# A macaron Mamba block: where ScalarE copies the turned pieces of h, among the steps of softplus

## What was changed

ScalarE copies the first two turned pieces of h behind relu and ahead of e = exp(-|a|), and the third behind exp(dt A) of chunk 5, state 1, ahead of 1 + e. Before, all three stood behind ln(1 + e). TensorE's, VectorE's and GpSimd's programs are the same.

```diff
                     last.then_inc(S["sp_relu"], 1)
+                if k.end:
+                    hidden_piece(k, 0)
+                    hidden_piece(k, 1)
+                if k.prep:
                     act.wait_ge(S["sp_abs"], pr)
                     nc.scalar.activation(sp_exp[:], sp_abs[:], ACT.Exp, scale=-1.0).then_inc(S["sp_exp"], 1)
                 dA(k, 5, 1)
+                if k.end:
+                    hidden_piece(k, 2)
                 if k.prep:
 
                     act.wait_ge(S["sp_exp"], pr)
                     act.wait_ge(S["sp_relu"], pr)
                     nc.scalar.activation(a_ps[:], sp_exp[:], ACT.Identity, bias=1.0).then_inc(S["sp_one"], 1)
                     nc.scalar.activation(sp_ln[:], sp_exp[:], ACT.Ln, bias=1.0).then_inc(S["sp_ln"], 1)
-                if k.end:
-                    for q in range(NF):
-                        hidden_piece(k, q)
```

## The program it belongs to

```python
x = x + 0.5 * ffn(layernorm(x))
x = x + mamba(layernorm(x))
x = x + 0.5 * ffn(layernorm(x))

def ffn(x):                      # 128 -> 352 -> 128
    h = silu(fp4_linear(x, w_gate)) * fp4_linear(x, w_up)
    return fp4_linear(h, w_down)          # h is quantized too

def mamba(x):                    # 256 inner features, 16 states
    xi, z = split(x @ in_proj_w.T)
    xc = silu(causal_conv4(xi))
    dt_raw, B, C = split(xc @ x_proj_w.T)
    dt = softplus(dt_raw @ dt_proj_w.T + dt_proj_b)
    h[t] = exp(dt[t] * A) * h[t-1] + dt[t] * xc[t] * B[t]
    y[t] = sum_n(h[t] * C[t]) + xc[t] * D
    return (y * silu(z)) @ out_proj_w.T
```

## The kernel as it stood

| what | value |
|---|---|
| median of 3 runs | 793.85 us (791.6 to 794.32) |
| profiled execution | 792.98 us, span 791.2 us |
| VectorE busy | 703.1 us (89%), 984 instructions |
| TensorE busy | 585.9 us (74%) |
| GpSimd busy | 564.0 us (71%) |
| ScalarE busy | 540.1 us (68%), 1207 instructions |
| VectorE in 40 slices, tenths | 7432999999999999999999999999999999999632 |
| granted TensorE clock, mean | 0.876 |

### One profiled run, no edit

One profiled execution on the slowest core, in us unless ns is written; L12 is line 12 of the kernel. 1 busy time (PEld: TensorE's weight loads), 2 busy tenths in 40 slices (PEclk: granted clock), 3 DMA queues, 4 the chain that ended last, 5 costly groups with the idle time before them and its releaser, 6 DMA issues. The chain is left out here.

```text
span 791.2 us, 9694 instructions
## 1 busy us (share of the span) xinstructions
PE 585.9 (74%) x3095; PEld 459.3 (58%) x3095; DVE 703.1 (89%) x984; ACT 540.1 (68%) x1207; POOL 564.0 (71%) x382
## 2 busy tenths in 40 slices
PE   2567778777778868687787788586887868776565
PEld 1244566666556747576575667475765756656444
DVE  7432999999999999999999999999999999999632
ACT  3545867777777677867767776778677667784443
POOL 4341778686868777878868697877788796878532
PEclk9678888999988979889998989899899989998876
DMA  3005241423141513333321414133334224340000
GB/s 83 1 7 145 78 167 61 161 88 135 70 151 56 174 53 118 110 110 93 115 88 65 164 55 169 58 110 111 107 90 135 60 78 145 131 143 4 5 9 18
DMA packets 30064, 73.58 MB, mean 93 GB/s; under 512 B 3292, under 2 KB 13629, under 8 KB 30013
## 3 DMA queue, kind: packets, MB, share of 16 engines
q1 hardware_dynamic: 29024, 72.53, 28.5%
q10 hardware_dynamic: 988, 0.43, 0.2%
HBM read 70.33 MB, written 2.62 MB: 92 GB/s over the span
## 5 line engine op out<-in xcount | busy, mean ns | idle before, releaser
L373 POOL TENSOR_TENSOR hC<-hs,BC 128x1024 f32<-128x1024 f32 x128 | 359.9, 2812 | 28.7 <-DVE hs L740 27.6
L740 DVE TENSOR_TENSOR_SCAN hs<-dA_ps,dBx 128x512 f32<-128x512 f32 x176 | 211.2, 1208 | 0.0
L470 ACT ACTIVATE dA_ps<-dt,negA 128x255 f32<-128x255 f32 x352 | 151.7, 468 | 45.0 <-DVE hs L740 44.5
L720 DVE TENSOR_TENSOR dBx<-BC,dtx_ps 128x1024 f32<-128x1024 f32 x128 | 152.8, 1194 | 0.0
L894 PE MATMUL y_ps<-ident,hC 128*128 128x128 f32 x1024 | 139.8, 285 | 14.6 <-POOL hC L373 14.6
L894 PEld LDWEIGHTS y_ps<-ident,hC 128*128 128x128 f32 x1024 | 124.2, 148 | 26.5 <-POOL hC L373 16.9
L740 DVE TENSOR_TENSOR_SCAN hs<-dA_sb,dBx 128x512 f32<-128x512 f32 x80 | 110.0, 1407 | 0.0
L908 PE MATMUL f_ps<-wguT,xqT 128*128 128x352 f32 x64 | 33.5, 614 | 57.2 <-ACT xc L528 56.7
L365 POOL TENSOR_TENSOR x_xn<-x_q,x_sc 128x256 f32<-128x256 f32 (+1 forms) x22 | 18.3, 830 | 77.5 <-DVE x_q L645 77.5
L1032 PE MATMUL f_ps<-wdT,hqT 128*128 128x128 f32 (+1 forms) x384 | 70.4, 334 | 2.3 <-ACT hqT L505 2.3
L954 PE MATMUL a_ps<-nT,inT 128*128 128x256 f32 x256 | 68.7, 429 | 0.0
(11 more groups left out here) (150 smaller groups left out, 1230.4 us busy)
## 6 DMA issues: line engine op xcount, KB each, us to landing
BC<-bc_rows SPq DMA_DIRECT2D x64, 1024.0 KB, 5.9
fx<-in_L_attn_x_dram SPq DMA_DIRECT2D x16, 128.0 KB, 2.1
out_dram<-yo SPq DMA_DIRECT2D x16, 128.0 KB, 1.9
bc_rows<-bc SPq DMA_DIRECT2D x16, 32.0 KB, 1.5
in_raw<-in_L_attn_in_proj_w_dram ACTq DMA_DIRECT2D x1, 256.0 KB
sg<-in_L_ffn_w_down_dram SPq DMA_DIRECT2D x1, 176.0 KB, 3.7
sg<-in_L_ffn_w_gate_dram SPq DMA_DIRECT2D x1, 128.0 KB, 3.4
sg<-in_L_ffn_w_up_dram SPq DMA_DIRECT2D x1, 128.0 KB, 3.8
```

The costliest lines, as they stand in the source:

```text
L373: nc.gpsimd.tensor_tensor(hC[b][:], hs[b][:], C.unsqueeze(2).to_broadcast([P, CN, NH, L]), ALU.mult).then_inc(S["hC_ok"], 1)
L470: last = nc.scalar.activation(dst[:, hh, 1:L], dt[p][:, hh, 1:L], ACT.Exp, scale=negA[:, hh, s:s + 1])
L720: nc.vector.tensor_tensor(dBx[c % 2][:], BC[g][:, 0, at:at + CN, :].unsqueeze(2).to_broadcast([P, CN, NH, L]), dtx_ps[:].unsqueeze(1).to_b ...
L740: nc.vector.tensor_tensor_scan(hs[s][:, j].rearrange(flat), dA.rearrange(flat), dBx[c % 2][:, j].rearrange(flat), 0.0, ALU.mult, ALU.add). ...
```

## A guess before measuring

The prediction took VectorE to bound the kernel through the middle of the run. Some 5 us of its waits for dt won back, less 1 us for new waits for 1 + e, gave 793.9 - 4 = 789.9 us, between 787.2 and 793.0 us.

## Measured

About level: a run takes 0.45% less time than it did.

The kernel with the change takes 789.51 us (median of 11 runs, 788.64 to 791.77) against 793.88 us (11 runs, 791.6 to 794.43): a ratio of 0.9955, 95% interval 0.9944 to 0.9967. The traces compared are of executions that took 792.98 us before (span 791.2) and 788.64 us after (span 786.8). The lines of VectorE, of ScalarE behind relu and of TensorE have moved down by three to six.

The account below looks back on a forecast made before the run.

Parts of the forecast that it names:

- VectorE bounds the kernel: Middle of the run: VectorE is busy 9 tenths or more in 33 of 40 slices; only its waits can go.
- The waits that the change can touch: VectorE's waits: 9.2 us for dt in eight places, one of 2.7 us in the first round; 2.5 us for 1 + e.
- about 1 us of slack: On ScalarE, 1 + e ends at about 439.7, not 438.05; VectorE takes it at 440.76, leaving about 1 us.
- The down projection starts 0.9 us earlier: On TensorE, the projection starts at about 439.6 instead of 440.48 us; dt comes 0.5 to 1 us earlier each round.
- The sums of the chunk ahead of it: TensorE's queue sums a chunk of hC first, about 1.05 us, so the projection can't use all of 1.2 us.
- Eight rounds: Rounds where VectorE waits for dt give back at most about 0.9 us each, some 5 us in all.
- The sum, 789.9 us: Whole kernel: 793.9 - 4 = 789.9 us, from some 5 us won less 1 us for new waits for 1 + e.
- The other side: VectorE's chain gains 1.65 us of copies in about four rounds, about 797 us; slower by over 0.3%: chance 0.07.

## Review

### Why the prediction came near the time, and what it had wrong

The main cause, for the larger part of the gain, is TensorE's clock. Before the change TensorE stood still for 2.3 to 3.8 us in each round with a softplus, waiting for ScalarE to copy the first turned piece of h, and after that stretch it often ran at 1.2 GHz through the down projection and into the sum of the softplus terms, which dt waits for. The earlier copies keep TensorE at work. This was shown without moving a copy: with ScalarE's old order and a few repeated transposes put into that stretch of TensorE the kernel took 790.14 us against 793.16 us, a ratio of 0.9955, which is the ratio of the change (789.51 against 793.88 us). By the medians that is 3.0 of 4.4 us. Below, "the first round" is the first one with a softplus, and "filler" means these transposes.

Point by point:

- "VectorE bounds the kernel, so only its waits can be won back." Partly. Its waits were won back, but its busy time is no constant: it rose by 6.3 us, as the rounding of h, no longer held up by the wait for dt, runs beside GpSimd's product with C and takes 2.66 us where it took 1.63.
- "The waits that the change can touch are those for dt and one for 1 + e." This missed one. In the first round VectorE also waited for x, the halved down projection, and that wait fell from 4.60 to 0.45 us; the one for dt fell only from 2.70 to 2.00. So the length of the wait for dt was no bound on what the round could give.
- "Softplus has about 1 us of slack behind the moved copies, and new waits for 1 + e cost 1 us." Near: they rose from 2.5 to 4.0 us, 0.66 us of it in the first round, where VectorE then still waited 2.00 us for dt, and 0.89 us in one late round.
- "The down projection starts 0.9 us earlier, and dt 0.5 to 1 us." A little more, in a later round at full clock: from the start of relu to that of the projection were 5.07 us before and 3.64 after, and to dt's copy 11.49 and 10.40. The sums of the chunk ahead of it, which the prediction named as the limit, did not hold the projection: TensorE waited 0.76 us for the third copy.
- "Eight rounds give at most 0.9 us each, some 5 us." This step failed: it took TensorE's durations as fixed. In the traced pair the first round gave 4.03 us, 2.4 of them by the clock (1.0 and not 0.50 in the four microseconds of the projection) and 1.6 by the earlier start; from there to the end only 0.3 us more was gained (712.9 and 712.6 us). The later waits, 6.5 us for dt and 2.3 us for |h| (h_m, from ScalarE), went for the most part into the rounding of h, 7.7 us longer, and the 1.7 us that were left at 738 us were lost in the last rounds, where TensorE's granted clock was 0.68 and not 1.00. With the new order in the later rounds alone the kernel took 792.86 us against 793.44 us.
- The sum, 789.9 us, came out near the measured 789.51 us by luck: in the traced pair one round gave what was expected of eight, for another reason.
- "The other side: 1.65 us of copies land on VectorE's own chain in about four rounds, 797 us." Four times 1.65 us would be 6.6 us, so about 800 us and not 797. It did not happen; the one late round with a new wait for 1 + e lost 0.89 us there, and its product of dt no longer waited 1.80 us.

The first and later rounds do not add up, which the prediction took for granted: the new order in the first round alone gave 794.02 us (no gain), in the later ones alone 792.86, in both 789.51. The later rounds, if TensorE stands still in them, mostly lose the lead again: with the new order in the first round and filler in the later ones the kernel took 788.99 us. How they lose it is shown only in part. From the first product to the end are 712.9 us in the kernel before. Three traces had a lead and the old order later: with the new order in the first round alone, 712.4 us in one execution (788.42 us, though it had nine slow starts) and 715.3 in another; with filler in the first round alone, 715.7. In the 715.3 us VectorE waited 1.50 us for a halved down projection and 1.19 us for dt in two late rounds, behind slow starts. In the 715.7 us the later waits for dt and |h| were 3.5 us longer than before, and the rounding 2.3 us shorter. In which rounds the clock is slow changes from one execution to the next, and one trace of each does not settle it.

A page bears on this. The Trainium skill, "TensorE: Matmul & The Clock Gate", section "What's actually happening", says that activity releases the gate on the array's clock, 1.2 GHz after idling and 2.4 when busy, and that the number of slow products at the start of one kernel differs from run to run. The traces agree on the two levels: 0.50 in the stretch after 3.18 us at rest, 1.00 with the filler. They show the difference between runs in the middle of a kernel too: 0.74 in one execution and 1.00 in another of the same kernel from 70 to 74 us.

### What to carry to other kernels

Where an engine waits on a chain that has time to spare, look at what the wait does to TensorE: a rest like these (2.3 to 3.8 us) in front of a chain that ends on time at full clock can leave the chain late at half clock, and the cost then shows as another engine's wait. Compare the durations of the same product line from round to round (0.90 and 1.49 us here) before pricing anything from one round. A filler on TensorE that changes no result is a cheap way to tell "earlier" from "faster clock", and a wait won back may return as a longer instruction: the rounding of h ended 1.5 us behind GpSimd's product whether it began early or late.

### What was not expected of the hardware

- Before the change TensorE's rests of 2.26 to 2.28 us were followed by slow products in five of ten rounds, and those of 2.49 to 3.83 us in four of five of the later rounds (1.26 to 1.49 us against 0.90 or less). So was a rest of 1.49 us in one execution of two of the same kernel. Rests of 0.96 us, with filler, were followed by slow products in none of the twenty such rounds of two traces.
- Adding work to TensorE, 24 small transposes in the first round and 12 in each later one, made the kernel 3.0 us faster.
- The first rounding step of h, 128x1408, took 1.63 us clear of GpSimd's product with C. Where it began 0.8 to 1.2 us before that product's end it took 2.30 to 2.67 us, and ended 1.48 us behind that end in all 16 such rounds of the traces before and after: it did not finish until GpSimd's instruction had.
